# Attention over 32 images: the value sums of a group start 11 steps after its first tile, not 12

**Profile.** How to read it: one execution, slowest core, us unless ns; L and a number is a source line. 1 busy time by engine, 2 the same in 40 slices (tenths; PEclk the granted TensorE clock), 3 DMA queues, 4 the chain that set the end, 5 groups by cost and what they waited for, 6 DMA issues and landing times.

```text
span 868.9 us, 12654 instructions
## 1 busy us (share of the span) xinstructions
PE 820.3 (94%) x3882; PEld 684.0 (79%) x3882; DVE 794.1 (91%) x961; ACT 684.4 (79%) x981; POOL 685.7 (79%) x329
## 2 busy tenths in 40 slices
PE   1098999999999999999999999999999999999998
PEld 1076888888888888888888888888888888888887
DVE  5789999999999999999999999999999999999984
ACT  4569887888888878887877788887878887877882
POOL 1117888888888889888888898888888988888873
PEclk9999999999999999999999999999999999999999
DMA  9919888898889889888989989989889888887882
GB/s 362 409 66 229 195 236 231 241 247 228 223 222 239 230 233 252 228 228 231 223 236 229 237 230 239 225 225 234 226 237 255 227 219 237 223 211 207 220 229 78
DMA packets 80207, 199.34 MB, mean 229 GB/s; under 512 B 27141, under 2 KB 27658, under 8 KB 80138
## 3 DMA queue, kind: packets, MB, share of 16 engines
q1 hardware_dynamic: 61164, 148.41, 59.4%
q10 hardware_dynamic: 18974, 50.11, 26.0%
HBM read 48.50 MB, written 17.83 MB: 76 GB/s over the span
## 4 chain that ended last, share of the span: by engine, by line
PE 87%; DMA 7%; DVE 2%; ACT 2%; issue 1%; ACTq 0%; SPq 0%; DVEq 0%
PE value_sums L935 37%; PE scores L911 13%; PE scores L912 13%; PE scores L913 13%; PE projected L891 6%; DMA pt_low<-turned 4%; DMA turned<-in_x 3%; PE projected L884 2%; PE projected L882 2%; PE projected L883 2%; DVE neg_max L718 1%; PE scores L870 1%; DVE stats L639 1%; ACT probs L591 1%; DVE turned L730 0%
## 5 line engine op out<-in xcount | busy, mean ns | idle before, releaser
L411 POOL TENSOR_TENSOR pt_low<-pt_low,pt_high 128x1024 fp32r<-128x1024 f32 x252 | 603.6, 2407 | 110.8 <-ACT pt_high L543 110.1
L718 DVE TENSOR_REDUCE neg_max<-scores 128x1 f32<-128x1024 f32 x256 | 310.0, 1211 | 40.0 <-PE scores L913 39.8
L543 ACT CAST pt_high<-pt_low 128x1024 fp32r<-128x1024 f32 x252 | 264.5, 1050 | 86.2 <-DMA pt_low<-turned 68.4
L591 ACT ACTIVATE probs<-scores,neg_max 128x1024 f32<-128x1024 f32 x254 | 283.4, 1116 | 61.3 <-DVE neg_max L718 59.0
L730 DVE STREAM_TRANSPOSE turned<-probs 128x1024 f32<-128x1024 f32 x252 | 308.7, 1225 | 0.8 <-DMA pt_low<-turned 0.8
L911 PE MATMUL scores<-x_high,y_high 128*128 128x512 f32 x512 | 206.6, 404 | 6.0 <-ACT probs L591 4.9
L912 PE MATMUL scores<-x_low,y_high 128*128 128x512 f32 x512 | 200.4, 391 | 0.0
L913 PE MATMUL scores<-x_high,y_low 128*128 128x512 f32 x512 | 199.6, 390 | 0.0
L935 PE MATMUL value_sums<-pt_high,v_high 128*128 128x512 f32 x504 | 135.0, 390 | 0.1
L935 PE MATMUL value_sums<-pt_low,v_high 128*128 128x512 f32 x504 | 134.7, 389 | 0.0
L935 PE MATMUL value_sums<-pt_high,v_low 128*128 128x512 f32 x504 | 134.6, 389 | 0.0
(11 more groups left out here) (138 smaller groups left out, 507.7 us busy)
## 6 DMA issues: line engine op xcount, KB each, us to landing
pt_low<-turned SPq DMA_DIRECT2D x630, 128.0 KB, 3.4
pt_low<-turned ACTq DMA_DIRECT2D x378, 128.0 KB, 3.6
x_in<-in_x SPq DMA_DIRECT2D x32, 512.0 KB, 5.7
inv_rows<-inverses SPq DMA_DIRECT2D x63, 256.0 KB, 4.2
out_dram<-x_in SPq DMA_DIRECT2D x31, 512.0 KB, 4.5
turned<-in_x SPq DMA_DIRECT2D x27, 512.0 KB, 7.6
inverses<-inv_blocks SPq DMA_DIRECT2D x63, 16.0 KB
turned<-in_x SPq DMA_DIRECT2D x2, 256.0 KB, 7.2
```

What stands on the lines that cost most here:

```text
L411: nc.gpsimd.tensor_tensor(slab(pt_low[:, slot, a]), raw_slab(slot, a), slab(pt_high[:, buf, a]).bitcast(F32), ALU.subtract).then_inc(pt_lo ...
L543: nc.scalar.copy(pt_high[:, buf, a].rearrange("p m i -> p (m i)"), raw_slab(slot, a)).then_inc(pt_high_ready, 1)
L591: nc.scalar.activation(prob, scores[j % 2][:, :], ACT.Exp, bias=neg_max[:, s:s + 1], scale=1.0, accum_out=row_sum[:, s:s + 1]).then_inc(ex ...
L718: nc.vector.tensor_reduce(neg_max[:, j % SMALL:j % SMALL + 1], scores[j % 2][:, :], axis=AX.X, op=ALU.max, negate=True).then_inc(max_ready, 1)
```

**Timings so far.**

- time, median of 3 runs: 870.65 us (869.9 to 872.17)
- time of the profiled execution: 870.66 us
- its span in the trace: 868.9 us
- granted TensorE clock, mean: 0.999
- busy: TensorE matmul / VectorE / ScalarE / GpSimd: 94% / 91% / 79% / 79%
- chain that ended last: TensorE / DMA / VectorE / ScalarE: 87% / 7% / 2% / 2%

**Task.**

```python
mean = jnp.mean(x, axis=(0, 2, 3), keepdims=True)
var = jnp.var(x, axis=(0, 2, 3), keepdims=True)
t = (x - mean) * jax.lax.rsqrt(var + EPS)
t = t * gamma[None, :, None, None] + beta[None, :, None, None]
t = t.reshape(B, C, H * W).transpose(0, 2, 1)
kqv = t @ W_kqv.T + b_kqv
q, k, v = jnp.split(kqv, 3, axis=-1)
s = jnp.einsum('bnc,bmc->bnm', q, k) / scale
attn = jax.nn.softmax(s, axis=-1)
o = jnp.einsum('bnm,bmc->bnc', attn, v)
o = o @ W_proj.T + b_proj
o = o.transpose(0, 2, 1).reshape(B, C, H, W)
return o + x
```

**Change tried.** PV_LAG is 11 instead of 12. OUT_LAG, which is PV_LAG + GROUP, becomes 15 instead of 16. So the quarters of the value sums on TensorE stand at lags 11 to 14, and the scaling and the output on VectorE at lag 14; in steps of a batch the two go from steps 3 and 7 to steps 2 and 6. The last pair's loops, PAIR + OUT_LAG steps, have one step less. The lags of the moves, casts, subtractions and inverses stay.

```diff
 SLAB_LAG = 7
-PV_LAG = SLAB_LAG + GROUP + 1
+PV_LAG = SLAB_LAG + GROUP
 TURN_INVERSES_LAG, WRITE_INVERSES_LAG = 5, 6
 OUT_LAG = PV_LAG + GROUP
```

**Predicted.** The prediction took TensorE to bound the steady state. From 870.65 us it took 0.5 us for the pipeline's ends and added 1.2 us for stalls on y_low, giving about 871.3 us, range 868.9 to 877.0 us.

**Outcome.** The edit hardly moved the run time (+0.33%).

With the change the kernel takes 873.88 us (median of 8 runs, 869.35 to 875.83) against 870.49 us before (8 runs). The ratio is 1.0033, 95% interval 1.0022 to 1.0045: by the ratio slower by about 2.9 us (the two medians lie 3.4 us apart). That is inside the range forecast and above the 871.3 us named as likeliest. "Within 0.3%" had the largest chance, 0.60; the measured 0.33% falls just outside it, under "slower by over 0.3%", which had 0.34, and the interval reaches to both sides of that border. The profiled execution took 875.25 us, with a span of 873.4 us; its clock was granted in full.

What follows compares the result with a forecast made beforehand.

Steps and rivals of the forecast that it cites:

- Within 0.3%: Whole kernel: the time changes by at most 0.3% either way; chance 0.60.
- slower by over 0.3%: Whole kernel: the time grows by more than 0.3%; chance 0.34.
- VectorE in steps 2 and 6 has nearly no slack.: VectorE, steps 2 and 6: scaling, turn and output precede y_low, leaving about 0.1 us before TensorE needs it.
- An average stall of 0.02 us in 62 places makes 1.2 us.: TensorE, score tiles needing y_low, twice in 25 us: it mostly arrives in time; small stalls add 1.2 us.
- The ends of the pipeline give between 0 and -1.4 us; I take -0.5.: Fill and tail: 1.36 us of matmuls move into the fill, seemingly lost at the end; taken as -0.5 us.
- The reason given for the loss: Tail: the last full group's first quarter already waited 0.58 us for a cast that comes no earlier.
- TensorE hardly waits in the steady state, so there is nothing to win there.: TensorE between 100 and 840 us: its stalls were put at 0.3 us, so no gain was expected.

**Why the prediction was right in direction and range, and what its sum left out.**

The main cause, in one sentence: VectorE's scaling and output of the value sums, moved into the steps in which it also has y_low to write, delay the next row maximum and its exponential, and with them transfers that ScalarE issues behind its exponentials, until now and then an exponential comes too late for TensorE. With the value sums early but scaling and output left in steps 3 and 7 of a batch the kernel took 869.25 us (ratio 0.9988, 0.9979 to 0.9997), not 873.88 (ratio 1.0033).

Some words for what follows. y_low is the low part of a projection; the score tiles of steps 0 and 4 of a batch are the first that need a newly written half of it. A slab is one of the four blocks of 32 partitions of a group's turned probabilities; ScalarE casts one slab in each step. Four transfers of 128 KB, here called moves, bring a slab; for three slabs of four ScalarE issues two of these moves. The slack of an exponential is the time from its end to the start of the score tile two steps on, which needs it. The values are those of batches 3 to 29 of each profiled run.

**"VectorE in steps 2 and 6 has nearly no slack." Right.** The prediction put it at 0.1 us for y_low. Measured against the point 0.22 us before the matmul that needs it, y_low has -0.02 us of slack for the tile of step 4 and 0.07 us for the next batch's first tile; before the change it had 1.3 and 1.6 us. (In step 4 the weight load itself stands only 0.03 us before its matmul, so y_low is in time there.)

**"An average stall of 0.02 us in 62 places makes 1.2 us." The size was about right for half of the places; it is not a wait for y_low.** Step 0 became 0.025 us longer in every batch (2.720 to 2.745 us), about 0.8 us over the kernel; step 4 did not. The tile of step 0 does not start late: its weight load stands 0.22 us before its first matmul in 26 of 27 batches, as before. The next five matmul starts follow each other at 0.228 to 0.236 us instead of 0.227. With the output done a step later, so that y_low ends 0.7 us before it is needed, step 0 is 2.720 us again; what slows these matmuls is not shown.

**The step that failed: only y_low was followed, not what stands behind it on VectorE.** The prediction priced the queue of steps 2 and 6 up to y_low and stopped; its sum has nothing for the row maxima of steps 3 and 7, which stand behind it. In the changed kernel the row maximum of step 3 starts 1.70 us after its scores instead of 0.36, that of step 7 0.89 us instead of 0.11. The exponential of step 7 then had 0.58 us of slack on average, where it had 1.45. That alone stalls nothing. The chain goes on through DMA, as ScalarE's timeline of the changed kernel shows for batch 12 and the start of batch 13 (start, duration, instruction, idle before; ACTq and SPq are the DMA issues of ScalarE and SyncE):

```profile
357.56 1.12 ACT L591 ACTIVATE probs<-scores,neg_max 128x1024 f32<-128x1024 f32 x1 [0.95 <-DVE neg_max L718]
...
357.90 1.17 ACTq L551 DMA_DIRECT2D pt_low<-turned  x2
...
363.49 1.05 ACT L543 CAST pt_high<-pt_low 128x1024 fp32r<-128x1024 f32 x1 [1.69 <-DMA pt_low<-turned]
363.55 0.52 SPq L280 DMA_DIRECT2D x_in<-in_x  x1
...
363.68 1.16 ACTq L551 DMA_DIRECT2D pt_low<-turned  x2
...
364.44 1.11 ACT L591 ACTIVATE probs<-scores,neg_max 128x1024 f32<-128x1024 f32 x1
...
370.17 1.05 ACT L543 CAST pt_high<-pt_low 128x1024 fp32r<-128x1024 f32 x1 [1.91 <-DMA pt_low<-turned]
...
371.13 0.57 ACT L534 CAST v_high<-projected 128x512 fp32r<-128x512 f32 x1
...
371.60 1.12 ACT L591 ACTIVATE probs<-scores,neg_max 128x1024 f32<-128x1024 f32 x1
```

The exponential at 357.56 us (step 3) waited for its row maximum, and the two moves at 357.90 us stand behind it in ScalarE's program. The cast at 363.49 us (step 5) waits 1.69 us for the second of them, so the exponential of step 5 is late and the next two moves leave from 363.68 us on. The cast of step 7 waits 1.91 us for the second of those, and behind it stand v_high and the exponential of step 7, at 371.60 us, although its row maximum was done by 370.12 us. TensorE waits for that exponential:

```profile
372.86 0.19 PEld L911 LDWEIGHTS scores<-x_high,y_high 128*128 128x128 f32 x1 [1.15 <-ACT probs L591]
372.86 0.50 PE L911 MATMUL scores<-x_high,y_high 128*128 128x512 f32 x1 [0.73 <-ACT probs L591]
```

The chain that ended last, 357 to 373 us of the changed kernel, runs the same way (start, duration, what):

```profile
356.39 1.14 DVE neg_max L718
...
358.44 4.97 DMA pt_low<-turned
...
364.22 5.84 DMA pt_low<-turned
...
371.70 0.56 ACT probs L591
...
372.86 0.50 PE scores L911
```

The same stretch with only the value sums early shows no such chain: no cast waits over 0.7 us.

```profile
356.25 1.11 ACT L591 ACTIVATE probs<-scores,neg_max 128x1024 f32<-128x1024 f32 x1
...
361.89 1.11 ACT L591 ACTIVATE probs<-scores,neg_max 128x1024 f32<-128x1024 f32 x1 [0.54 <-DVE neg_max L718]
361.95 1.24 ACTq L551 DMA_DIRECT2D pt_low<-turned  x2
362.70 0.68 SPq L280 DMA_DIRECT2D x_in<-in_x  x1
...
366.59 1.05 ACT L543 CAST pt_high<-pt_low 128x1024 fp32r<-128x1024 f32 x1 [0.32 <-DMA pt_low<-turned]
...
368.69 1.12 ACT L591 ACTIVATE probs<-scores,neg_max 128x1024 f32<-128x1024 f32 x1 [0.57 <-DVE neg_max L718]
```

The delay at issue is the smaller part. ScalarE's second move of step 3 leaves 5.12 us after its score tile on average, instead of 3.77 before the change. The cast of step 5 then starts 2.87 us after its tile (4.08 at the latest) instead of 1.69 (2.40). But ScalarE's second move of step 5 leaves only 0.2 us later on average, and 1.0 us in batch 12; what grows is the time until it lands. In six batches (8, 10, 12, 13, 25 and 26) it left after SyncE's 512 KB load of x, which is issued 4.14 us after the same tile's start, and took 5.26 to 5.92 us to land. In 19 others of the 27 it took 3.63 to 4.24 us. Before the change, and with only the value sums early, it never left behind that load. No run held the load back, so that it lengthens the move is read from this comparison and not tested.

Averages and extremes (us; times are counted from the start of the score tile of that step, the landing from the issue):

| kernel | second move of step 5: issued, mean / latest | lands after, mean / longest | step 7: end of row maximum | step 7: start of cast, mean / latest | slack of step 7, mean / least | gaps over 0.15 us from tile 20 on | ratio |
|---|---|---|---|---|---|---|---|
| before | 3.85 / 3.98 | 4.04 / 5.12 | 2.88 | 1.06 / 2.08 | 1.45 / 0.91 | 2, 0.69 | 1 |
| changed | 4.07 / 4.82 | 4.49 / 6.98 | 3.66 | 1.68 / 4.04 | 0.58 / 0.14 | 6, 4.39 | 1.0033 |
| only value sums early | 3.73 / 3.99 | 3.94 / 4.60 | 2.88 | 0.85 / 1.43 | 1.50 / 1.50 | 0 | 0.9988 |
| changed, output a step later | 3.95 / 4.04 | 4.03 / 6.77 | 3.00 | 1.11 / 3.77 | 1.34 / 0.14 | 1, 0.92 | 0.9997 |
| changed, stores and inverse reads as before | 4.02 / 5.34 | 4.19 / 6.51 | 3.66 | 1.35 / 3.57 | 0.68 / 0.14 | 5, 2.38 | 1.0021 |

In the changed kernel 8 of 27 exponentials of step 7 were held by the cast and v_high rather than by the row maximum; before it was 3, never far enough to matter. That the late cast is part of it was tested: with the exponential ahead of the cast in step 7 the gaps of step 1 went and the time was 871.84 us (1.0019). The links from the exponential of step 3 to the late transfer are read from the traces; no run cut them one by one.

These links do not explain every stall. In two batches of the changed kernel (17 and 19) ScalarE's moves of step 5 left in time, 3.39 and 3.95 us after the tile, and the second still needed 6.40 and 6.98 us to land. Two of the five gaps of step 1 stand behind them, 1.8 of 3.6 us; why the transfers were slow is open. In both, the two issues themselves took long, 2.29 and 2.74 us together instead of about 1.2. Batch 19 also has the one gap left when the output is a step later.

The Trainium skill says in PSUM — Partial Sum Buffer, section Engine vs sequencer instructions, that ScalarE's, VectorE's and GpSimd's queues are strictly first in, first out. The trace agrees: the exponential whose row maximum was done by 370.12 us started at 371.60, behind the cast.

**"The ends of the pipeline give between 0 and -1.4 us; I take -0.5." Inside the range, smaller than taken.** In the changed kernel's profile fill and tail make 0.24 - 0.38 = -0.14 us, with only the value sums early 0.47 - 0.74 = -0.27 us; each is one profiled run. The reason given for the loss was that the last group's first quarter waits for a cast that comes no earlier. It held in the main: that quarter waits 1.38 us instead of 0.58, and its cast is 0.40 us earlier, counted from the last score tile.

**"TensorE hardly waits in the steady state, so there is nothing to win there." Right, but for under 1 us.** With only the value sums early the stretch from tile 16 to tile 255 took 0.83 us less, of which 0.69 us are the two gaps of before.

The sum, -0.5 + 1.2 us, gave 871.3 us; the measured loss of 2.9 us is larger by the gaps ahead of six score tiles, a term that the sum didn't have (3.7 us more gaps in the profiled run). That the result still lies in the range is owed to the range's width, up to 877.0 us, and not to that term having been foreseen.

**What to carry to other kernels.**

Moving work to another step of a software pipeline moves everything that stands behind it in that engine's queue. So price the whole queue of the step, up to the instruction that the tightest loop waits for, not just the first consumer. And when an exponential or any other compute step has DMA issues behind it in the same program, its slack is also that of the transfers: a delay that TensorE never sees directly can come back half a batch later as a late slab. Here a move that left 0.3 to 0.9 us later, behind a 512 KB load instead of ahead of it, landed 1.7 to 2.8 us later than the usual one. The two parts of this edit were separable, and the better kernel was the value sums early with scaling and output left alone (869.25 us).

**What the runs showed of the hardware.**

With 0.58 us of average slack in step 7, TensorE lost time ahead of only 6 of 236 score tiles: the average says little, the rare late transfer decides. The casts' starts in step 7 spread from about 0.8 to 4.04 us after the score tile in the changed kernel, and from 0.6 to 2.08 us before, with the same transfers of 128 KB.

When y_low ended only 0.07 us before the weight load of the batch's first score tile could need it, the cost was not a visible wait but 0.025 us in the step. The load stood where it always stands, and the first five matmuls behind it came up to 0.236 us apart instead of 0.227. No row of the waits shows it; only the comparison of the steps' medians did (2.745 against 2.720 us, and 2.720 again where y_low had 0.7 us to spare). How the one leads to the other is not shown: the tile of step 4, with a y_low as late, took no longer.

ScalarE's moves of 128 KB took 3.63 to 4.24 us to land in 19 of 27 batches of the changed kernel, and 5.26 to 5.92 us in the six in which SyncE's 512 KB load had been issued just ahead.
